# Image normalisation, box filter and wavelet pyramid on one core: the pyramid put among the steps of the next image

**Trace summary.** One profiled execution on the slowest core, in us unless ns is written; L12 is line 12 of the kernel. 1 busy time (PEld: TensorE's weight loads), 2 busy tenths in 40 slices (PEclk: granted clock), 3 DMA queues, 4 the chain that ended last, 5 costly groups with the idle time before them and its releaser, 6 DMA issues. The chain is left out here.

```text
span 1217.6 us, 27838 instructions
## 1 busy us (share of the span) xinstructions
PE 1070.4 (88%) x11484; PEld 943.4 (77%) x11484; DVE 981.4 (81%) x2197; ACT 545.8 (45%) x1007; POOL 318.5 (26%) x213
## 2 busy tenths in 40 slices
PE   0699989998999899999896996799778996899965
PEld 0699989998999899999785883588646884578734
DVE  7488848886787768865686999879996999969996
ACT  5323352335432442124454553845456553755446
POOL 0344014411343034411122440044301441034400
PEclk9999999999999999999997997999988998989988
DMA  9563177506861567200006000580016500330005
GB/s 389 207 253 133 54 318 267 209 21 276 320 228 43 233 267 255 74 1 1 1 2 276 1 2 1 212 341 1 2 69 269 215 1 2 146 131 1 1 36 241
DMA packets 27449, 167.38 MB, mean 137 GB/s; under 512 B 3168, under 2 KB 3296, under 8 KB 11872
## 3 DMA queue, kind: packets, MB, share of 16 engines
q1 hardware_dynamic: 23904, 141.04, 30.1%
q10 hardware_dynamic: 3456, 25.17, 5.0%
HBM read 107.47 MB, written 58.72 MB: 136 GB/s over the span
## 5 line engine op out<-in xcount | busy, mean ns | idle before, releaser
L356 PE MATMUL ps<-Whi,conv_mem 128*128 128x128 f16 x2048 | 345.1, 220 | 8.0 <-POOL conv_mem L757 8.0
L357 PE MATMUL ps<-Wlo,conv_mem 128*128 128x128 f16 x2048 | 345.1, 220 | 0.0
L358 PE MATMUL ps<-Whi,conv_mem 128*128 128x128 f16 x2048 | 345.0, 220 | 0.0
L780 POOL TENSOR_TENSOR conv_mem<-x,conv_mem 128x512 f16<-128x512 f32 x128 | 147.7, 1155 | 377.0 <-ACT conv_mem L684 377.0
L356 PEld LDWEIGHTS ps<-Whi,conv_mem 128*128 128x128 f16 x2048 | 201.1, 98 | 8.5 <-POOL conv_mem L757 5.7
L357 PEld LDWEIGHTS ps<-Wlo,conv_mem 128*128 128x128 f16 x2048 | 201.2, 98 | 0.0
L358 PEld LDWEIGHTS ps<-Whi,conv_mem 128*128 128x128 f16 x2048 | 201.2, 98 | 0.0
L684 ACT ACTIVATE conv_mem<-x 128x512 f16<-128x512 f32 x128 | 80.6, 630 | 155.1 <-DVE x L1096 155.1
L506 PE MATMUL ps<-cst,work 128*128 128x256 f32 x512 | 143.0, 405 | 0.0
L757 POOL TENSOR_TENSOR conv_mem<-conv_mem 128x1161 f16<-128x1161 f32 x32 | 74.2, 2321 | 253.0 <-ACT conv_mem L596 253.0
L519 PE MATMUL ps<-boxm,conv_mem 128*128 128x256 f16 x1024 | 132.7, 273 | 0.0
(11 more groups left out here) (182 smaller groups left out, 1830.4 us busy)
## 6 DMA issues: line engine op xcount, KB each, us to landing
x<-x_pairs SPq DMA_DIRECT2D x32, 1024.0 KB, 6.6
out<-x SPq DMA_DIRECT2D x32, 1024.0 KB, 3.9
x_dram<-x ACTq DMA_DIRECT2D x24, 1024.0 KB, 6.5
x<-x_dram SPq DMA_DIRECT2D x24, 1024.0 KB, 12.6
conv_mem<-x_blocks SPq DMA_DIRECT2D x32, 580.5 KB, 3.9
work<-x_blocks SPq DMA_DIRECT2D x32, 580.5 KB, 3.8
x<-coeff SPq DMA_DIRECT2D x8, 1024.0 KB, 6.0
cst<-const SPq DMA_DIRECT2D x1, 1290.0 KB, 21.9
```

What stands on the lines that cost most here:

```text
L356: mm(o, xh, Whi[:, d, :], start=d == 0, stop=False)
L357: mm(o, xh, Wlo[:, d, :], start=False, stop=False)
L358: last = mm(o, xl, Whi[:, d, :], start=False, stop=d == 3)
L780: gp.tensor_tensor(xlo[e].rearrange("p r w -> p (r w)"), X[h][:, ch, :, :].rearrange("p r w -> p (r w)"), xhi[e].rearrange("p r w -> p (r ...
```

**Old kernel.**

- median of 3 runs: 1219.95 us (1214.08 to 1221.2)
- profiled execution, its own time: 1219.36 us
- its span: 1217.6 us
- mean granted TensorE clock: 0.956 of full
- busy over the span: PE, DVE, ACT, POOL: 88%, 81%, 45%, 26%
- last stage, 654.0 to 1217.6 us: DVE busy: 502.36 of 563.6 us
- the same, ACT and POOL busy: 298.21 and 147.70 us
- box steps alone, 666 to 736 us: DVE, PE busy: 70.00 and 68.38 of 70 us
- pyramid alone, 745 to 780 us: DVE, PE, ACT busy: 32.96, 28.31 and 22.64 of 35 us

**Task.**

```python
def _gn(v, G=16, eps=1e-05):
    g = v.reshape(B_, G, C_ // G, H_, W_)
    m = jnp.mean(g, axis=(2, 3, 4), keepdims=True)
    s = jnp.var(g, axis=(2, 3, 4), keepdims=True)
    return ((g - m) / jnp.sqrt(s + eps)).reshape(v.shape)
...
x = x + _L0_conv_ref(_gn(x), L0_conv_weight, L0_conv_bias)   # 3x3 convolution
x = x + _L1_conv_ref(_gn(x), coeff_real, coeff_imag, proj)   # 32 x 32 Fourier modes
x = x + _L2_conv_ref(_gn(x))                                 # box 17 x 17, mean
x = x + _L3_conv_ref(_gn(x))                                 # pyramid
...
K = jnp.outer(k1, k1)              # k1 = [0.25, 0.5, 0.25]
for level in range(3):
    sh, sw = (H // 2 ** level, W // 2 ** level)
    temp = result[:, :, :sh, :sw]
    approx = conv(temp, K, padding='SAME')
    result = result.at[:, :, :sh // 2, :sw // 2].set(approx[:, :, ::2, ::2])
```

**Modification.** The four images become one run of steps: step n of 0 to 127 is a channel of the box pipeline, and group m of all 32 pyramid groups starts at step 41 + 4m, so that the pyramid of an image is done among the steps of the next. The pyramid's tiles move to memory of their own, with one buffer for the column sums and one for the second level instead of two, three instead of four for the first level. Among the PSUM banks, the column product, the column sums of the box and the first level have one bank each instead of two, the second and third level share one. bn_stats goes: the box addition puts out the sum of each partition (accum_out), and ScalarE squares the channel with a sum of its own; mean and mean square come from one matmul. In the step of VectorE the box addition now comes ahead of the spectral addition; on ScalarE the square comes behind the second copy. The fetch of the image after next goes group by group, one group behind the store.

```diff
@@ -207,11 +207,16 @@
         xhi, xlo = f16parts(conv_mem, 0), f16parts(conv_mem, 1024)
         thi, tlo = f16parts(conv_mem, 2048), f16parts(conv_mem, 3072)
-        uw = [conv_mem[:, 1024 * e:1024 * (e + 1)].rearrange("p (c r n) -> p c r n", c=4, r=2) for e in range(2)]
-        L1 = [conv_mem[:, 2048 + 512 * e:2560 + 512 * e].rearrange("p (c n) -> p c n", c=4) for e in range(4)]
-        L2 = [conv_mem[:, 4096 + 256 * e:4352 + 256 * e].rearrange("p (c n) -> p c n", c=4) for e in range(2)]
-
-        R = [work[0:64, 5120 + 512 * e:5632 + 512 * e].rearrange("p (c n) -> p c n", c=4) for e in range(4)]
+        uw = work[:, 5120:6144].rearrange("p (c r n) -> p c r n", c=4, r=2)
+        L1 = [work[:, 6144 + 512 * e:6656 + 512 * e].rearrange("p (c n) -> p c n", c=4) for e in range(3)]
+        L2 = conv_mem[:, 4096:4352].rearrange("p (c n) -> p c n", c=4)
+        R = [work[0:64, 7680 + 512 * e:8192 + 512 * e].rearrange("p (c n) -> p c n", c=4) for e in range(3)]
+        totals = bst[:, :, :].rearrange("p c s -> p (c s)")[:, 0:128].rearrange("p (k n c) -> p k n c", k=2, n=2)
+        squares = c("dw")
+        norms = [norm2[:, :, :], of_bst1[:, 576:672].rearrange("p (n g) -> p n g", n=6)]
         ps = ctx.enter_context(nc.psum_tensor("ps", [P, 8, 512], F32))
         ps_mean, ps_var, ps_col = ps[:, 7, 0:G], ps[:, 7, G:2 * G], ps[:, 7, 2 * G:2 * G + 2]
...
@@ -231,17 +236,32 @@
...
         stored = [sem(f"stored{k}") for k in range(B)]
         def sums_of(layer, i):
-            return {0: 6 * i, 1: 6 * i + 3, 3: 24 + 2 * i}[layer]
+            return {0: 6 * i, 1: 6 * i + 3, 3: 24 + i}[layer]
...
+        def x1_count(k):
+            return (0, 64, 48, 80)[k]
+        STEPS = 41 + 4 * 8 * B + 11
+        def group_at(step, lag):
+            m = step - lag - 41
+            return m // 4 if m >= 0 and m % 4 == 0 and m // 4 < 8 * B else None
+        def image_of_stats(step, at):
+            m = step - at - C
+            return m // C if m >= 0 and m % C == 0 and m // C < B else None
...
+            def fetch(k, g):
+                sp.dma_start(channels(1 - k % 2, g), x1_dram[ORDER[k], :, 4 * g:4 * g + 4]).then_inc(x_in[1 - k % 2][g], 16)
...
-                    sp.wait_ge(S["right_added"], k * 8 + g + 1)
-                    sp.wait_ge(S["left_added"], k * 8 + g + 1)
-                    sp.dma_start(out[b, :, 4 * g:4 * g + 4], channels(1 - k % 2, g)).then_inc(stored[k], 16)
-                if k + 2 < B:
-                    sp.wait_ge(stored[k], 128)
-                    fetch(k + 2)
+            for g in range(8):
+                fetch(1, g)
+            for m in range(8 * B):
+                k, g = m // 8, m % 8
+                if g == 0 and 1 <= k < B - 1:
+                    sp.wait_ge(stored[k - 1], 128)
+                    fetch(k + 1, 7)
+                sp.wait_ge(S["wave_added"], m + 1)
...
@@ -482,97 +505,111 @@
...
+            def cols(m):
+                k, g = m // G, m % G
+                b = ORDER[k]
+                if m:
+                    pe.wait_ge(S["u_ready"], m)
+                mm(ps[:, 5, 0:256], T[:, b % 2, 2 * g:2 * g + 2, :, :].rearrange("p o v j -> p (o v j)"), ev[:, b // 2, :],
+                   start=True, stop=True).then_inc(S["col_done"], 1)
+            def spec(n):
+                if n % 2 == 0:
+                    pe.wait_ge(S["u_ready"], n // 2 + 1)
+                if n >= 2:
+                    pe.wait_ge(S["spec_added"], n - 1)
+                for r in range(2):
+                    last = mm(ps[:, n % 2, 256 * r:256 * r + 256], U[n // 2 % 4][:, 128 * r:128 * r + 128],
+                              c("g")[:, W * (n % 2):W * (n % 2) + W], start=True, stop=True)
+                last.then_inc(S["spec_done"], 1)
+            def box1(n):
+                pe.wait_ge(S["xhi_ready"], n + 1)
+                pe.wait_ge(S["xlo_ready"], n + 1)
+                if n >= 2:
+                    pe.wait_ge(S["tlo_ready"], n - 1)
...
+            def box2(n):
+                pe.wait_ge(S["thi_ready"], n + 1)
+                pe.wait_ge(S["tlo_ready"], n + 1)
+                if n:
+                    pe.wait_ge(S["box_added"], n)
+                for r in range(2):
                     for wh in range(2):
...
+            def rows1(m):
...
+                pe.wait_ge(S["uw_ready"], m + 1)
+                if m:
+                    pe.wait_ge(S["l1_ready"], m)
+                for r in range(2):
+                    last = mm(ps[:, 6, :].rearrange("p (c n) -> p c n", c=4), d1v[:, r, :], uw[:, :, r, :], start=r == 0, stop=r == 1)
+                last.then_inc(S["rows1_done"], 1)
+            def low(src, dv, at, half):
+                o = ps[:, 7, at:at + 4 * half].rearrange("p (c n) -> p c n", c=4)
+                mm(o, dv[:, 0, :], src[:, :, 0:2 * half:2], start=True, stop=False)
+                mm(o, dv[:, 1, :], src[:, :, 1:2 * half:2], start=False, stop=False)
+                return mm(o[:, :, 1:half], dv[:, 1, :], src[:, :, 1:2 * half - 2:2], start=False, stop=True)
+            def low2(m):
+                pe.wait_ge(S["l1_ready"], m + 1)
+                if m:
+                    pe.wait_ge(S["l3_placed"], m)
+                low(L1[m % 3], d2v, 0, 64).then_inc(S["low2_done"], 1)
+            def low3(m):
+                pe.wait_ge(S["l2_ready"], m + 1)
+                pe.wait_ge(S["l2_placed"], m + 1)
+                low(L2, d3v, 256, 32).then_inc(S["low3_done"], 1)
+            def sums(k):
+                pe.wait_ge(S["u_ready"], min((C * (k + 1) + 8) // 2 + 1, G * B))
+                pe.wait_ge(S["sums_ready"], sums_of(3, k) + 1)
+                mm(ps[:, 5, 256:256 + 2 * G], c("var"), st[:, 0:2, 0:G].rearrange("p n g -> p (n g)"),
+                   start=True, stop=True).then_inc(S["sums_done"], 1)
+            cols(0)
+            cols(1)
+            for n in range(STEPS + 1):
+                m = group_at(n, 2)
+                if m is not None:
+                    rows1(m)
+                m = group_at(n, 4)
+                if m is not None:
+                    low2(m)
+                if n < C * B:
+                    spec(n)
+                if 2 <= n < C * B + 2:
+                    box1(n - 2)
+                if n % 2 == 1 and (n + 3) // 2 < G * B:
+                    k = image_of_stats(n, 7)
+                    if k is not None:
+                        pe.wait_ge(S["summed"], k + 1)
+                    cols((n + 3) // 2)
+                if 3 <= n < C * B + 3:
+                    box2(n - 3)
+                m = group_at(n, 5)
+                if m is not None:
+                    low3(m)
+                k = image_of_stats(n, 6)
+                if k is not None:
...
@@ -669,82 +706,91 @@
...
             act.wait_ge(S["scales_ready"], 1)
...
+            def columns_out(m):
+                place, g = PLACE[ORDER[m // G]], m % G
+                act.wait_ge(S["col_done"], m + 1)
+                act.activation(U[m % 4], ps[:, 5, 0:256], ident, bias=scales[:, 1, place, g:g + 1],
+                               scale=scales[:, 0, place, g:g + 1]).then_inc(S["u_ready"], 1)
+            def high(n):
+                act.wait_ge(S["spec_added"], n + 1)
+                if n >= 4:
+                    act.wait_ge(S["box1_done"], n - 3)
+                act.activation(xhi[n % 4].rearrange("p r w -> p (r w)"), X[1 - n // C % 2][:, n % C, :, :].rearrange("p r w -> p (r w)"),
+                               ACT.Copy).then_inc(S["xhi_ready"], 1)
...
+            def square(n):
+                act.wait_ge(S["box_added"], n + 1)
+                if n:
+                    act.wait_ge(S["box_counted"], n)
+                act.activation(squares, X[1 - n // C % 2][:, n % C, :, :].rearrange("p r w -> p (r w)"), ACT.Square,
+                               accum_out=totals[:, n // C % 2, 1, n % C:n % C + 1]).then_inc(S["box_counted"], 1)
+            def first_out(m):
+                k, g = m // 8, m % 8
+                if g == 0:
+                    act.wait_ge(S["norm_ready"], k + 1)
+                act.wait_ge(S["rows1_done"], m + 1)
+                if m >= 3:
+                    act.wait_ge(S["wave_added"], m - 2)
+                for q in range(2):
+                    last = act.activation(L1[m % 3][:, 2 * q:2 * q + 2, :].rearrange("p c n -> p (c n)"), ps[:, 6, 256 * q:256 * q + 256], ident,
+                                          bias=norms[k % 2][:, 1, 2 * g + q:2 * g + q + 1], scale=norms[k % 2][:, 0, 2 * g + q:2 * g + q + 1])
+                last.then_inc(S["l1_ready"], 1)
+            def second_out(m):
+                act.wait_ge(S["low2_done"], m + 1)
+                if m:
+                    act.wait_ge(S["low3_done"], m)
+                src = ps[:, 7, 0:256].rearrange("p (c n) -> p c n", c=4)
+                act.activation(L2, src, ACT.Copy).then_inc(S["l2_ready"], 1)
+                act.activation(L1[m % 3][0:32, :, 0:64], src[0:32], ACT.Copy)
+                act.wait_ge(S["l1_placed"], m + 1)
```

(168 more changed lines are left out.)

214 lines of the change are left out of this document (27 added, 187 removed).

**Effect.** The kernel now needs 0.55% more time.

| | before | after |
|---|---|---|
| median | 1218.24 us (20 runs) | 1223.32 us (20 runs) |
| ratio | 1 | 1.0055, 95% interval 1.0034 to 1.0076 |
| span of the profiled execution | 1217.6 us | 1223.9 us |
| DVE, ACT, POOL busy over the span | 81%, 45%, 26% | 74%, 51%, 28% |
| first to last spectral addition | 655.0 to 1151.8: 496.8 us | 657.8 to 1135.7: 477.9 us |

The change makes the kernel half a per cent slower. VectorE has some 70 us less to do (981.4 us busy before, 911.7 after), and the time does not follow. Some executions of these kernels run longer at a lower granted clock; the medians count them and the ratios leave them out.

The account below looks back on a forecast made before the run. Steps were bounded by a cross-engine loop lengthened by the box addition, then by TensorE's 3.5 us, taken as 3.75. From 655 us, 133 + 341 + 68 us end the span at 1197, time about 1199 us, range 1168 to 1238.

Parts of the forecast that it names:

- A step becomes 3.2 us: Before the pyramid joins: box addition ahead of the next spectral addition adds 0.65 us per step; 41 steps take about 133 us.
- The 128 us: Time the prediction gave the kernel before for one image and its pyramid, against 133 us for the first 41 changed steps.
- VectorE's full row and the loop: Kernel before: VectorE's four operations and the cycle spectral addition, two ScalarE copies, low part were called equally long, 2.53 us.
- A woven step takes 3.75 us: Steps carrying the next images and a quarter pyramid group each: 91 of them, 341 us, ending at 1129 us.
- ScalarE's row: Left half, second level, column copy and square ahead of one high copy in four, adding over 1 us to that step.
- The end takes 68 us behind step 132: Last image's statistics, eight groups with single buffers at about 6 us each, drain and store: 68 us, to 1197 us.
- The other side, at 1235 us: Strongest counter-case: single PSUM banks and ScalarE's queue make woven steps 4.15 us, adding 36 us; slower by over 1%: 0.18.

**Why the prediction was wrong.**

The main cause of the outcome: the weaving does overlap the pyramid with the next images, but it makes nearly every step longer, and that gives the gain back. A step took 2.53 us before; after the change it took 3.20 us in the 41 steps ahead of the pyramid and 4.07 us on average in the 86 woven ones. From the first to the last spectral addition the kernel needed 477.9 us instead of 496.8 (18.9 less); behind it stands more of the pyramid than before, ten column sums instead of eight, at 6.57 us a group instead of 5.2, so that the end took 88.2 us instead of 65.8 (22.4 more). The stage also began 2.8 us later, which is not the change's doing: over all runs it began between 655.0 and 658.0 us. Together the span is 6.3 us longer.

Two orders of instructions, neither of them needed for the weaving, cost more than that. With the spectral product put ahead of the pyramid's matmuls on TensorE the kernel took 1209.0 us, ratio 0.9912 to the kernel before where the change had 1.0055; with VectorE's old order in the 41 steps ahead of the pyramid as well, 1180.48 us, ratio 0.9676. So these two orders account for about 43 us of the 1223. The time of 1223.3 us lies inside the stated range of 1168 to 1238, and it moved the other way than the forecast of 1199 us.

Step by step, as the prediction put it:

- "A step becomes 3.2 us, because the box addition stands in the loop": right. It was 3.20 us against 2.53, and the pyramid joined in at 785.4 us where 788 was forecast. The 41 steps took 127.6 us instead of 133, as the first three are shorter (1.50, 1.29 and 2.54 us). The 128 us that the prediction set beside the 133 as the kernel before's is wrong: from the first spectral addition of one image to that of the next that kernel takes 140.3 us; the sum does not use it. Behind the longer step lay the reading that VectorE's full row and the loop were equally long; with bn_stats taken out of the kernel before, the step stayed at 2.53 us, so that removing 87 us of VectorE was worth 11 us in all. The price of the order could be taken back: with the spectral addition first and the spectral product a step early it was 2.53 us a step again. With VectorE's order alone put back it came to 3.15 us, as the single bank of the box output ties the spectral product to the box addition.
- "A woven step takes 3.75 us": this is the step that failed. Measured were 4.07 us on average, 350.4 us for 86 steps instead of 322.5. These 28 us are the whole miss, as the span ended at 1223.9 us instead of 1197 and the other terms nearly cancel. TensorE's work was not mis-sized by much: it was busy 3.64 us a step, where 3.5 was forecast (2.4 and 0.95 us at a clock of 0.93 are 3.6). The two parts of the miss:
  - The regular pattern of four took 15.53 us, 3.88 a step, where my estimate had 15.0. ScalarE's row was seen: alone it makes its step 0.88 us longer than 3.2, where I had put over 1 us. What I left out was what TensorE does in its own order. It waited for ScalarE's copies with the third level, did the first level of the next group, 1.88 us, and only then the spectral product. With that product a step early the long step fell from 5.31 to 4.08 us and the pattern to 14.61. Over 86 steps the part is 11 us.
  - The steps in which an image's statistics are put together, three times. They stood in the forecast for the end only. One pair of steps took 5.21 and 8.49 us where the regular pair takes 3.64 and 5.31; the three together and some smaller ones are 16 us.
- "The end takes 68 us behind step 132": the size was right, with 87 us forecast from the last spectral addition on and 88.2 measured; this was in part luck. A group takes 6.57 us there, not 6, so other parts of the end were put too high, and its reason, the single buffers, is not what the trace shows: TensorE does the first level of the next group only behind the third level of this one, so that a group's levels and copies follow one another (lines below). The next group's column sum could go into its single buffer from 1178.50 us on; it started at 1180.04, behind VectorE's copy of the odd rows, and the column sums were complete at 1182.60, 0.6 us before TensorE took them up.
- "The other side, at 1235 us, is the single PSUM banks and the ScalarE block, which make a woven step 4.15 us": the time lay between the forecast and that way, with 4.07 us a step. The mechanism was half right. ScalarE's block is in the long step; TensorE's order and the statistics filled the rest. Of the single banks only that of the box output was looked at. In the 86 woven steps TensorE waited 14.8 us for the box addition that frees it, 7.7 of them in the three statistics steps. With the spectral addition first, the early spectral product and GpSimd's subtraction narrowed to 16 columns, the same bank allowed four woven steps in 13.9 us. What the banks cost in the changed kernel's own order no run shows by itself.

A group in the end of the kernel after, timeline (first level, its copy, second level, the last of its copies, third level, first level of the next group: 6.56 us):

```profile
1176.62 1.88 PE L560 MATMUL ps<-work,cst 128*128 128x512 f32 x4
...
1178.53 1.02 ACT L744 ACTIVATE work<-ps,bst 128x256 f32<-128x256 f32 x2 [1.17 <-PE ps L560]
...
1179.61 0.72 PE L565 MATMUL ps<-work,cst 128*128 128x256 f32 x2 [1.11 <-ACT work L744]
...
1181.91 0.38 ACT L756 ACTIVATE work<-ps 32x256 f32<-32x256 f32 x1
...
1182.43 0.47 PE L565 MATMUL ps<-conv_mem,cst 128*128 128x128 f32 x2 [1.21 <-ACT work L756]
...
1183.18 1.88 PE L560 MATMUL ps<-work,cst 128*128 128x512 f32 x4
```

The long pair of steps at the statistics, timeline of the kernel after:

```profile
791.21 1.21 DVE L1187 TENSOR_TENSOR work<-work,x 128x1016 f32<-128x1016 f32 x1
...
792.03 1.40 POOL L823 TENSOR_TENSOR conv_mem<-x,conv_mem 128x512 f16<-128x512 f32 x1 [3.80 <-ACT conv_mem L720]
...
792.34 1.12 DVE L1190 TENSOR_TENSOR work<-work,st 128x8 f32<-128x8 f32 x1
...
793.52 3.78 PE L560 MATMUL ps<-work,cst 128*128 128x512 f32 x4 [2.10 <-DVE work L1190]
...
797.09 1.91 PE L525 MATMUL ps<-cst,work 128*128 128x256 f32 x4
```

and the window on it:

```profile
792.20:799.10 6.90, 5.58 (x11) 2.94 (x12) 2.58 (x6) 0.85 (x3) 1.23 (x1) 0.51 0.00 0
```

The row of twelve small VectorE operations held back the box addition by 2 us, TensorE stood for 2.79 and then 2.10 us, and the granted clock fell to 0.51, the 1.2 GHz level. At that level the first level took 3.78 us instead of 1.88 and the spectral product 1.91 instead of 1.03, both ahead of the next spectral addition. That the idle time brought the clock down is read from the order of these events; no run isolates it.

VectorE's small border sum waited here as well, 1.12 us, for GpSimd's subtraction. This is the mild form of what cost most in the experiments. With the spectral addition first, the box addition comes between it and the pyramid's operations, and GpSimd's subtraction gets in first. In the run with this order and the early spectral product the column sum took 1728 ns on average instead of 1226, the border sum 824 instead of 255, the right half 904 and 750 (with one and the other buffer of factors) instead of 540. With the subtraction narrowed to 16 of 512 columns they were back at 1225, 167 and 541 ns, and the kernel went from 1229.67 to 1158.17 us. So the change's order on VectorE costs 0.67 us in each step without the pyramid and spares the woven ones (14.6 us for four with it, 16.5 without, both with the early spectral product): there the pyramid's operation starts first and it is GpSimd that is stretched (1356 ns on average over the stage instead of 1155), and its result is wanted two steps later only. The subtraction (POOL) and the column sum (DVE) in the kernel after:

```profile
822.26 1.22 DVE L1182 SCALAR_TENSOR_TENSOR work<-x 128x1024 f32<-128x1024 f32 x1
...
822.51 1.98 POOL L823 TENSOR_TENSOR conv_mem<-x,conv_mem 128x512 f16<-128x512 f32 x1 [2.09 <-ACT conv_mem L720]
```

and with the spectral addition first and the early spectral product:

```profile
826.96 1.40 POOL L824 TENSOR_TENSOR conv_mem<-x,conv_mem 128x512 f16<-128x512 f32 x1 [2.54 <-ACT conv_mem L721]
...
827.38 2.07 DVE L1183 SCALAR_TENSOR_TENSOR work<-x 128x1024 f32<-128x1024 f32 x1
```

The Trainium skill says in SBUF — State Buffer, section "Who interferes with whom", that a VectorE instruction with two inputs in SBUF contends with a GpSimd instruction that reads SBUF, and that the pair of ports is an exclusive lock for the whole instruction. The traces agree: an operation of 8 columns, which began at 792.34 us, ended at 793.46, within 0.03 us of a GpSimd subtraction begun 0.31 us before it.

**What to carry to other kernels.**

When a stage is woven into another, write down each engine's queue for one period and follow the loops across engines, not the sums: an engine that is 100% busy may only be as long as a loop through others, and then work taken off it buys nothing (87 us off, 11 us gained). In an in-order queue, put the instruction that the longest loop waits for ahead of filler work, one step early where buffers allow it; here that alone was worth over 1%, and VectorE's old order in the stretch without the pyramid over 2% more. Count the rare steps too, such as a reduction at the end of an image: here three of them cost 16 us over the regular pattern, more than the 11 us by which that pattern had been put too low.

**What the runs showed of the hardware.**

- A VectorE operation with both inputs in SBUF and a GpSimd subtraction exclude each other in these traces. With the column sum first, it kept its 1.22 us and the subtraction of 1.15 us took 1.98. With the subtraction first, the column sum took 2.07 us; the subtraction took 1.40 there, as a copy of VectorE's had begun 0.04 us before it. Even the subtraction of 16 columns, 286 ns at the median, took 1.14 us when it started 0.16 us behind a column sum. VectorE's scaling of the right half, with a single tensor input, was stretched as well (904 instead of 541 ns). VectorE's low part and box addition, each with one input in PSUM, were not: in 39 steps of the kernel after they began during the subtraction and took 0.69 and 0.74 us, the subtraction 1.16.
- Sums as a by-product: VectorE's read-out of 82 ns begins together with the next instruction, and the box addition with it holds VectorE for 0.67 us from start to start, against 0.66 without. ScalarE's read-out is recorded with 192 ns; the next instruction starts 0.09 us behind its start, so that it lengthens ScalarE's row by about 0.09 us each, some 12 us over 128 squares.
